# Attention phase: a new order of each period's work, with the split of the MLP weights as two operations at different places

## The edit

The programs of four engines get another order in a period; what is computed stays the same. On DVE `split_mlp_weights` becomes `split_mlp_high` and `split_mlp_low`, and the low half is taken one period later than the high half. `residual` moves ahead of slot 6, `add_output` of pair 0 moves behind the mask of slot 4, and the end of a period takes `take_attention` of graph 0 ahead of slot 6's inversion. On POOL the steps of the bias mask are gathered in other places (a period of its loop now spans another stretch, so the indices shift by one). On PE the first four `weigh` pieces move behind later pieces, and on ACT the copies of q and k move ahead of two exponentials, and slot 6 moves behind four copies.

```diff
@@ -400,36 +400,36 @@
                     root(1)
 
                     for t in PERIODS:
+                        if 0 <= t - 2 < GROUPS:
+                            normalise_round(t - 2, 7)
+                        if 1 <= t < GROUPS:
+                            mask(t, 1)
+                        if 1 <= t < GROUPS:
+                            mask(t, 2)
+                        if 1 <= t < GROUPS:
+                            mask(t, 3)
+                        if 0 <= t - 1 < GROUPS:
+                            normalise_round(t - 1, 0)
+                        if 0 <= t - 1 < GROUPS:
+                            normalise_round(t - 1, 1)
+                        if 0 <= t - 1 < GROUPS:
+                            normalise_round(t - 1, 2)
+                        if 0 <= t - 1 < GROUPS:
+                            normalise_round(t - 1, 3)
+                        if 2 <= t + 1 < GROUPS:
+                            root(t + 1)
+                        if t + 1 == GROUPS:
+                            mlp_root(pool, 0)
+                        if 1 <= t < GROUPS:
+                            mask(t, 4)
+                        if 1 <= t + 1 < GROUPS:
+                            mask(t + 1, 0)
                         if 0 <= t - 1 < GROUPS:
                             normalise_round(t - 1, 4)
-                        if 1 <= t + 1 < GROUPS:
-                            mask(t + 1, 2)
                         if 0 <= t - 1 < GROUPS:
                             normalise_round(t - 1, 5)
                         if 0 <= t - 1 < GROUPS:
                             normalise_round(t - 1, 6)
-                        if 0 <= t - 1 < GROUPS:
-                            normalise_round(t - 1, 7)
-                        if 1 <= t + 1 < GROUPS:
-                            mask(t + 1, 3)
-                        if 2 <= t + 2 < GROUPS:
-                            root(t + 2)
-                        if t + 2 == GROUPS:
-                            mlp_root(pool, 0)
-                        if 0 <= t < GROUPS:
-                            normalise_round(t, 0)
-                        if 0 <= t < GROUPS:
-                            normalise_round(t, 1)
-                        if 1 <= t + 1 < GROUPS:
-                            mask(t + 1, 4)
-                        if 0 <= t < GROUPS:
-                            normalise_round(t, 2)
-                        if 0 <= t < GROUPS:
-                            normalise_round(t, 3)
-                        if 1 <= t + 2 < GROUPS:
-                            mask(t + 2, 0)
-                        if 1 <= t + 2 < GROUPS:
-                            mask(t + 2, 1)
 
                 @block.tensor
                 def _(pe):
@@ -566,6 +566,22 @@
                     project(0, 7)
 
                     for t in PERIODS:
+                        if 0 <= t - 1 < GROUPS:
+                            weigh(t - 1, 0)
+                        if 0 <= t - 1 < GROUPS:
+                            transpose_probs(t - 1, 3)
+                        if 1 <= t < GROUPS:
+                            project(t, 6)
+                        if 0 <= t - 1 < GROUPS:
+                            weigh(t - 1, 1)
+                        if 1 <= t < GROUPS:
+                            scores(t, 0)
+                        if 1 <= t < GROUPS:
+                            project(t, 7)
+                        if 0 <= t - 1 < GROUPS:
+                            weigh(t - 1, 2)
+                        if 0 <= t - 1 < GROUPS:
+                            weigh(t - 1, 3)
                         if t == GROUPS + 1:
                             pe.wait_ge(pt_copied, GROUPS * SLOTS - 1)
                             mlp_up(0, 2)
@@ -607,10 +623,10 @@
                             fold_mlp_shift(0)
                         if 0 <= t < GROUPS:
                             scores(t, 1)
-                        if 0 <= t - 1 < GROUPS:
-                            weigh(t - 1, 6)
                         if t == 0:
                             fold_mlp_shift(1)
+                        if 0 <= t - 1 < GROUPS:
+                            weigh(t - 1, 6)
                         if 1 <= t + 1 < GROUPS:
                             project(t + 1, 2)
                         if 0 <= t - 1 < GROUPS:
@@ -623,26 +639,10 @@
                             project(t + 1, 4)
                         if 0 <= t < GROUPS:
                             transpose_probs(t, 1)
-                        if 0 <= t < GROUPS:
-                            weigh(t, 0)
+                        if 1 <= t + 1 < GROUPS:
+                            project(t + 1, 5)
                         if 0 <= t < GROUPS:
                             transpose_probs(t, 2)
-                        if 1 <= t + 1 < GROUPS:
-                            project(t + 1, 5)
-                        if 0 <= t < GROUPS:
-                            weigh(t, 1)
-                        if 0 <= t < GROUPS:
-                            transpose_probs(t, 3)
-                        if 1 <= t + 1 < GROUPS:
-                            project(t + 1, 6)
-                        if 1 <= t + 1 < GROUPS:
-                            scores(t + 1, 0)
-                        if 0 <= t < GROUPS:
-                            weigh(t, 2)
-                        if 0 <= t < GROUPS:
-                            weigh(t, 3)
-                        if 1 <= t + 1 < GROUPS:
-                            project(t + 1, 7)
 
                 @block.scalar
                 def _(act):
@@ -706,28 +706,28 @@
                             exponentials(t, 2)
                         if 0 <= t < GROUPS:
                             exponentials(t, 3)
+                        if 1 <= t + 1 < GROUPS:
+                            project(t + 1, 2)
                         if 0 <= t < GROUPS:
                             exponentials(t, 4)
                         if 1 <= t + 1 < GROUPS:
-                            project(t + 1, 2)
+                            project(t + 1, 3)
                         if 0 <= t < GROUPS:
                             exponentials(t, 5)
                         if 0 <= t < GROUPS:
                             copy_probs(t, 0)
                         if 1 <= t + 1 < GROUPS:
-                            project(t + 1, 3)
+                            project(t + 1, 4)
                         if 0 <= t < GROUPS:
                             copy_probs(t, 1)
+                        if 1 <= t + 1 < GROUPS:
+                            project(t + 1, 5)
+                        if 0 <= t < GROUPS:
+                            copy_probs(t, 2)
+                        if 0 <= t < GROUPS:
+                            copy_probs(t, 3)
                         if 0 <= t < GROUPS:
                             exponentials(t, 6)
-                        if 1 <= t + 1 < GROUPS:
-                            project(t + 1, 4)
-                        if 0 <= t < GROUPS:
-                            copy_probs(t, 2)
-                        if 1 <= t + 1 < GROUPS:
-                            project(t + 1, 5)
-                        if 0 <= t < GROUPS:
-                            copy_probs(t, 3)
                         if 0 <= t < GROUPS:
                             exponentials(t, 7)
                         if 0 <= t + 1 < GROUPS:
@@ -736,10 +736,10 @@
                             exponentials(t + 1, 1)
                         if 0 <= t < GROUPS:
                             copy_probs(t, 4)
+                        if 0 <= t < GROUPS:
+                            copy_probs(t, 5)
                         if 1 <= t + 2 < GROUPS:
                             project(t + 2, 0)
-                        if 0 <= t < GROUPS:
-                            copy_probs(t, 5)
                         if 0 <= t < GROUPS:
                             copy_probs(t, 6)
                         if 1 <= t + 2 < GROUPS:
@@ -813,18 +813,25 @@
                         nc.vector.reciprocal(shares[slot % 2][:, :, :], sums[slot % 2][:, :, :])\
                             .then_inc(shares_ready, 1)
 
-                    def split_mlp_weights(parts):
-                        for n in parts:
-                            raw, (hi, lo), k = (w1_raw, w1_s, n) if n < KH else (w2_raw, w2_s, n - KH)
-                            dve.wait_ge(mlp_loaded[0 if n < KH else 1], 16)
-                            c = COLS["ln2_g"].start + k
-                            gain = cols[:, c:c + 1] if n < KH else 1.0
-                            nc.vector.tensor_scalar(hi[:, k, :], raw[:, k, :], gain, None, ALU.mult)\
-                                .then_inc(mlp_hi_ready, 1)
-                            dve.wait_ge(mlp_hi_ready, n + 1)
-                            nc.vector.scalar_tensor_tensor(
-                                out=lo[:, k, :], in0=raw[:, k, :], scalar=gain, in1=f32(hi[:, k, :]),
-                                op0=ALU.mult, op1=ALU.subtract).then_inc(mlp_split, 1)
```

(115 more changed lines are left out.)

## The computation

```python
def first_layer(x, adj):
    nx = layernorm(x, ln1_g, ln1_b)
    q, k, v = (heads(nx @ w + b) for w, b in ((wq, bq), (wk, bk), (wv, bv)))   # 8 heads of 32
    bias = where(adj > 0, 0.1 * adj * adj, -inf)
    attn = softmax(q @ k.T / sqrt(32) + bias)
    x1 = x + (merge(attn @ v) @ wo + bo)
    n2 = layernorm(x1, ln2_g, ln2_b)
    return x1 + gelu(n2 @ w1 + b1) @ w2 + b2

def second_layer(x, adj):        # hop attention
    q, k, z0 = heads(x @ Wq.T + bq), heads(x @ Wk.T + bk), heads(x @ Wv.T + bv)
    p = softmax(where(adj == 0, -16384, q @ k.T))
    z = z0
    for _ in range(4):
        z = 0.9 * (p @ z) + 0.1 * z0
    return layernorm(x + merge(z), gamma, beta)
```

## Where the time went without the edit

| | us |
|---|---|
| median of three runs | 1240.72 |
| lowest, highest | 1240.54, 1240.75 |
| the profiled execution's own time | 1239.1 |
| its span in the trace | 1237.2 |

### One profiled run, no edit

How to read it: one execution, slowest core, us unless ns; L and a number is a source line. 1 busy time by engine, 2 the same in 40 slices (tenths; PEclk the granted TensorE clock), 3 DMA queues, 4 the chain that set the end, 5 groups by cost and what they waited for, 6 DMA issues and landing times.

```text
span 1237.2 us, 36973 instructions
## 1 busy us (share of the span) xinstructions
PE 1194.1 (97%) x13418; PEld 1033.2 (84%) x13418; DVE 1004.1 (81%) x3874; ACT 811.9 (66%) x2787; POOL 631.4 (51%) x551
## 2 busy tenths in 40 slices
PE   9899999999998999999999999799999999999985
PEld 8677878778786999999999999688888888888874
DVE  7788888888884776776776775579999999999996
ACT  3688988898986222222222322688888888888883
POOL 5767877778753121121121120366667666666763
PEclk9899999999998999999999999899999999999999
DMA  5101011010000100000000000000010010001001
GB/s 187 40 28 52 28 43 37 28 52 28 28 2 1 43 1 0 0 0 0 0 0 0 0 0 9 9 11 28 28 37 28 28 41 33 28 28 37 20 19 44
DMA packets 15179, 31.78 MB, mean 26 GB/s; under 512 B 1584, under 2 KB 4400, under 8 KB 15024
## 3 DMA queue, kind: packets, MB, share of 16 engines
q1 hardware_dynamic: 12336, 25.96, 6.2%
q10 hardware_dynamic: 2688, 3.81, 0.9%
HBM read 21.38 MB, written 8.39 MB: 24 GB/s over the span
## 4 chain that ended last, share of the span: by engine, by line
PE 84%; DVE 8%; DMA 4%; issue 2%; ACT 1%; POOL 1%; DVEq 0%; POOLq 0%; SPq 0%; ACTq 0%
PE bank L1062 15%; PE bank L182 14%; PE bank L221 12%; PE bank L1359 10%; PE bank L230 6%; PE bank L243 5%; PE bank L1369 5%; PE bank L1350 4%; PE bank L518 4%; DMA xin<-x_in 4%; PE bank L479 3%; PE bank L492 3%; PE bank L214 2%; DVE stats L757 1%; PE bank L174 1%
## 5 line engine op out<-in xcount | busy, mean ns | idle before, releaser
L1092 ACT ACTIVATE hid<-bank,b_folded 128x512 f32<-128x512 f32 x128 | 88.1, 689 | 252.8 <-PE bank L182 252.8
L684 ACT ACTIVATE probs<-probs,least 128x128 f32<-128x128 f32 x512 | 198.5, 395 | 45.0 <-DVE least L786 43.0
L1271 POOL TENSOR_TENSOR h_probs<-h_probs,shares 128x512 f32<-128x512 f32 x128 | 133.1, 1040 | 178.4 <-DVE shares L1613 176.9
L1488 ACT ACTIVATE h_probs<-h_probs,h_least 128x128 f32<-128x128 f32 x512 | 198.6, 398 | 5.1 <-DVE h_least L1601 5.1
L393 POOL TENSOR_TENSOR probs<-probs,a_shares 128x512 f32<-128x512 f32 x128 | 132.2, 1042 | 50.5 <-DVE a_shares L813 50.4
L1062 PE MATMUL bank<-w_hi,hid_hi 128*128 128x256 f32 x512 | 146.5, 286 | 1.8 <-DVE hid_lo L1114 1.8
L1062 PE MATMUL bank<-w_hi,hid_lo 128*128 128x256 f32 x512 | 145.6, 284 | 0.0
L1062 PE MATMUL bank<-w_lo,hid_hi 128*128 128x256 f32 x512 | 145.4, 284 | 0.0
L1112 DVE CAST hid_hi<-hid 128x512 fp32r<-128x512 f32 x128 | 85.0, 664 | 73.7 <-ACT hid L1092 73.7
L1359 PE MATMUL bank<-h_probsT,z 128*32 128x128 f32 x4096 | 129.8, 276 | 4.7 <-DVE z L1627 3.6
L156 POOL TENSOR_SCALAR var_eps<-moments 128x4 f32<-128x4 f32 x16 | 3.6, 228 | 242.0 <-DVE moments L151 241.9
(11 more groups left out here) (141 smaller groups left out, 3545.9 us busy)
## 6 DMA issues: line engine op xcount, KB each, us to landing
xin<-x_in SPq DMA_DIRECT2D x16, 512.0 KB, 3.6
out<-y SPq DMA_DIRECT2D x32, 256.0 KB, 2.0
adj_sb<-adj_in SPq DMA_DIRECT2D x16, 256.0 KB, 3.8
h_adj_sb<-adj_in SPq DMA_DIRECT2D x16, 256.0 KB, 3.0
acts<-w ACTq DMA_DIRECT2D x2, 1024.0 KB, 11.3
rows<-vec_rows ACTq DMA_DIRECT2D x1, 640.0 KB, 6.7
acts<-wq ACTq DMA_DIRECT2D x1, 256.0 KB, 4.8
acts<-wk ACTq DMA_DIRECT2D x1, 256.0 KB, 5.0
```

What stands on the lines that cost most here:

```text
L684: last = nc.scalar.activation(probs[pair][:, j, h, :], probs[pair][:, j, h, :], ACT.Exp, scale=-1.0, bias=least[pair][:, j, h:h + 1], accu ...
L1092: nc.scalar.activation(hid[m % RING][:, :], bank[m % RING][:, :], ACT.Gelu, bias=b1_folded[:, m:m + 1]).then_inc(gelu_done, 1)
L1271: nc.gpsimd.tensor_tensor(part, part, shares[slot % 2][:, :, :].unsqueeze(3) .broadcast_to([128, PAIR, KH, N]), ALU.mult).then_inc(normali ...
L1488: last = nc.scalar.activation(probs[pair][:, j, h, :], probs[pair][:, j, h, :], ACT.Exp, scale=-1.0, bias=least[pair][:, j * H + h:j * H + ...
```

## Forecast, written ahead of the run

TensorE was taken to bound the attention phase except while MLP weights are split. Terms: 5.0 us, perhaps another microsecond at the start, about 0.7 us lost at the end; about 5.2 us less, 1235.5 us, range 1232.0 to 1239.5.

## Timing with the edit

The edit saved 0.96% of the run time.

The changed kernel takes 1227.83 us (median of 6 runs, 1226.02 to 1228.66); the kernel before took 1239.76 us beside it (6 runs). The ratio is 0.9904 with a 95% interval of 0.9892 to 0.9916: 0.96% faster, about 12 us (10.4 to 13.4 by the interval). The two profiled executions differ by 10.5 us in their spans.

What follows compares the result with a forecast made beforehand.

Steps and rivals of the forecast that it cites:

- the eight periods with splits: Attention phase, 84.01 to 263.74 us: earlier load and later `weigh` remove TensorE's wait; periods fall from 22.47 to 21.84 us, 5.0 us.
- the first two periods may give another microsecond: First two periods of the attention phase: a possible further gain of a microsecond, on top of the later periods' 5.0 us.
- The end of the phase: TensorE's 2.00 us wait for GpSimd's normalised slots may lengthen by about 0.7 us through the later inversion of slot 3.
- The way to the other side: `add_output` before slot 3's inversion delays the first transpose; 0.5 us in 16 periods returns 8 us, about 1243.5 us; slower 0.11.

## Looking back

### Why the prediction had the sign right and the size wrong

The change makes the kernel 0.96% faster, about 12 us, where 5.2 us were forecast (1235.5 us, range 1232.0 to 1239.5; measured 1227.83 us; the terms as they stand, 5.0, 1 and -0.7 us, add up to 5.3).

**The main cause.** In the kernel before, VectorE's queue closes a loop: `residual` frees the buffer, the load of x takes 3.5 us, `norm_stats` waits for it, and behind `norm_stats` lies the attention of graph 0, for which TensorE waits; the delay comes back with the next scores. What stands ahead of `residual` lengthens the loop. Moving the split of the MLP weights alone took the kernel from 1237.06 to 1229.88 us, and moving `residual` alone from 1238.03 to 1231.64 us. Either is more than half of the gain. With `residual` alone moved the load went out 1.5 us earlier in its period, VectorE no longer waited for it, and the eight periods with splits fell from 22.47 to 21.84 us each, TensorE's own pace. With both put back into the changed kernel 7.7 us of its gain were gone; `residual` beside GpSimd's mask then also took 1.75 us, where it took 1.22 us before, so not all of that need be the queue's order. The two moves do not add up, for each takes away part of the same wait. In the whole change's profile these periods give 4.3 of 10.5 us; 6.9 us come from the start of the phase, where TensorE's clock takes a share, and the end gives 0.7 us back.

**The step that failed: "the first two periods may give another microsecond".** They gave 6.9 us: the time from the first scores to the first output fell from 38.37 to 34.89 us, and the time from there to the next group's from 25.27 to 21.86 us. The term had no row behind it, and it held nothing for the clock. In the two profiles TensorE's idle time there fell by 2.2 us (7.0 to 4.8 us) and its busy time for the same matmuls by 4.7 us (56.6 to 51.9 us), with a granted clock of 0.82 and 0.93 of full speed before and 0.90 and 1.00 after.

Two things keep VectorE and GpSimd back at the start that are not there or smaller in the even part of the phase, where a part of the split has 256 columns. First, the parts of periods 0 and 1 have 1024 columns: before, their two operations took 1.42 and 1.51 us in period 0, and 0.72 and 1.28 us in period 1, ahead of the residual. Second, GpSimd's root, which needs the third load's statistics, stood in front of two products that were ready: GpSimd waited 8.91 us, VectorE 2.54 and 1.25 us behind it, and TensorE 3.53 us behind those. At the same granted clock, 0.82, moving the split alone brought the first of the two times from 38.37 to 37.03 us. With GpSimd's new order alone it fell to 35.48 us, at 0.86; over the whole phase that order alone lost more than it won, 1240.78 against 1237.06 us.

The clock is read from the eight profiles of this study. Where its granted share in the first of the two times was 0.81 or 0.82, that time was 36.89 to 38.48 us (the kernel before and four of the runs); at 0.86, 0.90 and 0.95 it was 35.48, 34.89 and 32.63 us, and the shortest is not the changed kernel's but the one with `residual` put back. In the parts where the share was lower the clock stood at 1.2 instead of 2.4 GHz; before, such parts lie around the waits of 3.53 and 1.91 us. The second time tells no more about an order: at 1.00 it was 21.86 to 23.20 us, at 0.93 25.27 and 26.10 us, and moving the split, `residual` or TensorE's order alone each brought it to 1.00. How much is left at one clock can be estimated from whole executions: with a granted clock of 0.986 or 0.987 the kernel before took 1236.2 us (median of 12) and the changed kernel 1227.9 us (median of 4), 8.3 us less, though the two were not run side by side. By this estimate 3.6 of the 12 us go with the clock. Whether the new order keeps the clock up, by waiting less, or these executions only met a better one, no run separates: the kernel before had 0.980 to 0.987 in 37 executions, the changed kernel 0.986 to 0.990 in six.

**The eight periods with splits: size right, half of the reason wrong.** Forecast 5.0 us, measured 4.31 us (179.73 to 175.42 us over eight periods), and TensorE's wait for graph 0's attention went as forecast. But the load does not land earlier. Counted from the same matmul of `output` of group 4, `norm_stats` starts 12.28 us later before and 12.34 us later after, and the low half of graph 0's attention ends 15.03 us later in both. The residual does come earlier (6.15 us after that matmul, 7.54 us before), but the bias mask on GpSimd now ends behind it, at 151.69 us against 150.53 us, and holds the load. What changed is TensorE's side: the `weigh` that needs graph 0's attention now starts 16.19 us after that matmul, behind a projection, where it stood waiting until 15.19 us. With TensorE's order alone that wait went as well, but the kernel took 1236.14 against 1237.06 us: TensorE, now almost without waits, took 22.17 us a period (one took 23.06 us), with splits and without, 0.3 us more than its own pace before (21.84 us), most of it at two matmuls that start late behind ScalarE's copies of q and k. The changed kernel, with ScalarE's order changed too, takes 21.87 us. With `residual` moved alone the periods fell to 21.84 us without TensorE's new order. So either side can free these periods, and the whole change does both.

**The end of the phase: size right.** Forecast 0.7 us lost, measured 0.66 us. The wait named in the forecast, TensorE's for the last group's normalised slots, grew by 0.42 us (2.00 to 2.42 us); the rest is other waits, of 0.44 and 1.10 us after the change where one of 1.15 us followed before. The agreement rests on the clock as well: in the last period its granted share was 0.76 in both profiles, and with `residual` moved alone, at 1.00, the end of the phase took 128.36 us, 2.06 us less than before.

**The way to the other side** did not come. `add_output` ahead of the inversion of slot 3 would have made the transposes wait for GpSimd in every period; between 100 and 360 us the waits of the changed kernel have no row in which a transpose on TensorE waits for GpSimd's product.

What stays open: ScalarE's new order was not tried alone, and what each order is worth at the start was not measured at one and the same clock.

### What to carry to other kernels

Where a load may go out only when an instruction of the consumer's own queue has freed the buffer, the queue and the load form a loop, and every instruction ahead of the freeing one is paid in each turn; put the freeing instruction first, and fillers behind it. Price the first turns from their own rows, since shapes and queue order can differ there from the even part, and read TensorE's granted clock of a stretch before its gain is put down to an order. A change of one engine's order can move its own pace where another engine's order no longer fits it. An instruction that needs a late load should not stand in an in-order queue ahead of work that is ready.

### What the runs showed of the hardware

An overlap of VectorE and GpSimd can lengthen either. With `residual` on VectorE (a sum of two tensors in SBUF, 151.74 to 152.96 us) started 0.04 us ahead, GpSimd's add of 128 x 512 took 2.33 us, 1.05 us more than the 1.28 us that it took elsewhere, nearly the residual's 1.22 us. Where it started 0.33 us before the residual's end it took 1.49 us, 0.21 us more. With GpSimd's new order alone a step of the mask that started 0.86 us before the residual's end took 2.82 us, 0.89 us more than its 1.93 us. The Trainium skill, SBUF — State Buffer, "SBUF: two separate sides", says that VectorE, with two inputs in SBUF, and GpSimd share a port pair that whoever starts first holds for its whole instruction. These times agree with that. It is the likeliest way in which `residual` put back cost 4.5 us (2.6 us by the medians) although the load no longer waited for it: it had moved onto the mask's last step, which gates the load. No run took that overlap away by itself.

The start ahead of everything that was changed varies from one execution to another: the first scores began at 20.18 to 23.90 us in the eight profiles of this study. In the first 20 us TensorE's granted clock was 0.83 in the latest of them, 0.91 in the next (21.84 us) and 1.00 in the other six. That is why the stretches are counted from there and spans are not compared across experiments.
